# A two-layer vision tower with routed experts on one core: the last expert's results brought to their tokens by one-hot products, the other gathers started ahead of it, and each expert's results copied out within the next one's products

## The edit

It has three parts.

- **The last expert by one-hots.** `slots_dve` writes a second one-hot matrix, for expert 7 (`hot` gets an index: 0 for expert 0, 1 for expert 7). `back_rows_pe` (a new step "back" behind each "first") transposes it, ACT copies the transpose to `back` and `back_more`, and behind expert 7 `last_back_pe` multiplies it with `ye` of that expert, eight products, so that each token has its row of expert 7 in PSUM. `last_back_dve` adds it times `g_last`. `gates_dve` gets six small operations that take expert 7's share out of the gates of the gathered rows, but for rows beyond the 160th; it moves from behind the experts to between expert 0 and expert 1. Expert 7's rows are no longer stored.
- **The gathers begin early.** POOL waits for the stores of experts 0 to 6 alone. SP loads both places of layer 1's first weights behind the gathers; before, the first place was loaded during expert 7.
- **Copies in the next expert's products.** `rows_out_pe` of expert n runs in `split_first_pe` of expert n + 1, in front of its block f = 2, and `rows_out_dve` in `split_hidden_dve` of expert n + 1, behind DVE's steps at f = 2. The loops take the experts in pairs (1, 2), (3, 4), (5, 6), with 0 and 7 written out.

```diff
@@ slots_dve
-            nc.vector.scalar_tensor_tensor(hot[:, t, :], const[:, C_SLOT:], rowf[:, t, 0:1],
-                                           sel[:, t, 0:1].to_broadcast([P, CAP]), ALU.is_equal,
-                                           ALU.mult).then_inc(hot_ready, 1)
+            for i, e in enumerate((0, E - 1)):
+                nc.vector.scalar_tensor_tensor(hot[:, i, t, :], const[:, C_SLOT:], PLACE[layer][t][:, e:e + 1],
+                                               sel[:, t, e:e + 1].to_broadcast([P, CAP]), ALU.is_equal,
+                                               ALU.mult).then_inc(hot_ready, 1)
@@ gates_dve
+            st.step(nc.vector.tensor_scalar(beyond[:], rowf[:, :, E - 1], float((E - 1) * ROWS + CAP), None, ALU.is_ge))
+            st.step(nc.vector.tensor_tensor(last[:], g2[:], oh[:, :, :, E - 1], ALU.mult))
+            st.step(nc.vector.tensor_tensor(g_last[:], last[:, 0, :], last[:, 1, :], ALU.add))
+            st.step(nc.vector.tensor_tensor(g2[:], g2[:], last[:], ALU.subtract))
+            st.step(nc.vector.tensor_tensor(last[:], last[:], beyond[:].unsqueeze(1).to_broadcast([P, 2, NT]), ALU.mult))
+            st.step(nc.vector.tensor_tensor(g2[:], g2[:], last[:], ALU.add))
@@ order0 and order1: behind each "first"
+                yield "back", t
@@ new
+        LAST_BANK = (3, 4, 1, 2)
+        def last_back_dve(dve, st, layer, t):
+            dve.wait_ge(back_full, layer * NT + t + 1)
+            st.step(nc.vector.scalar_tensor_tensor(h[:, t, :], ps[:, LAST_BANK[t], 0:D], g_last[:, t:t + 1], h[:, t, :],
+                                                   ALU.mult, ALU.add))
+        def back_rows_pe(pe, layer, t):
+            pe.wait_ge(hot_ready, 2 * (layer * NT + t) + 2)
+            main_bank, more_bank = BACK_BANK[layer]
+            nc.tensor.transpose(ps[:, main_bank, t * P:(t + 1) * P], hot[:, 1, t, 0:P], ident)
+            mm = nc.tensor.transpose(ps[0:CT, more_bank, t * P:(t + 1) * P], hot[:, 1, t, P:CAP], ident)
+            if t == NT - 1:
+                mm.then_inc(T_full[ROUTE_NORM[layer]], 1)
+        def back_rows_act(act, layer):
+            main_bank, more_bank = BACK_BANK[layer]
+            act.wait_ge(T_full[ROUTE_NORM[layer]], NT + 1)
+            nc.scalar.copy(back[:], ps[:, main_bank, :])
+            nc.scalar.copy(back_more[0:CT, :], ps[0:CT, more_bank, :]).then_inc(T_taken[ROUTE_NORM[layer]], 1)
+        def last_back_pe(pe, m):
+            pe.wait_ge(m.z_taken, E + 1)
+            for t in range(NT):
+                nc.tensor.matmul(ps[:, LAST_BANK[t], 0:D], back[:, t * P:(t + 1) * P], ye[:, 1, 0, :], start=True, stop=False)
+                nc.tensor.matmul(ps[:, LAST_BANK[t], 0:D], back_more[0:CT, t * P:(t + 1) * P], ye[0:CT, 1, 1, :],
+                                 start=False, stop=True).then_inc(back_full, 1)
@@ split_first_pe
+                if f == BEHIND and before:                    # BEHIND = 2
+                    rows_out_pe(pe, m, n - 1)
@@ split_hidden_dve
+                if f == BEHIND and between is not None:
+                    between()
@@ moe_pe
+            split_first_pe(pe, m, 0, 0, before=False)
+            next_rows(1, 32)
+            pe.wait_ge(T_taken[ROUTE_NORM[L]], NT + 1)
+            split_second_pe(pe, m, 0, 0)
             with pe.Fori(0, E // 2 - 1) as it:
-                two_experts(it)
-            two_experts(E // 2 - 1, last=True)
+                split_first_pe(pe, m, 2 * it + 1, 1)
+                next_rows(0, 32 * it + 32)
+                split_second_pe(pe, m, 2 * it + 1, 1)
+                split_first_pe(pe, m, 2 * it + 2, 0)
+                next_rows(1, 32 * it + 64)
+                split_second_pe(pe, m, 2 * it + 2, 0)
+            split_first_pe(pe, m, E - 1, 1)
+            split_second_pe(pe, m, E - 1, 1)
+            rows_out_pe(pe, m, E - 1)
...
+            last_back_pe(pe, m)
@@ moe_dve
+            rows_of_next(0, 0, 16, first_rows)
+            split_hidden_dve(dve, m, 0)
+            rows_of_next(1, 1, 16)
+            gates_dve(dve, st, L)
...
+                split_hidden_dve(dve, m, 2 * it + 1, lambda: rows_out_dve(dve, m, 2 * it, 0, 32 * it + 32))
+                rows_of_next(2 * it + 2, 0, 16 * it + 32)
...
@@ moe_pool
-                pool.wait_ge(m.stored[s], 32 * (E // 2) + 32)
+                pool.wait_ge(m.stored[s], 32 * (E // 2 - s) + 32)
@@ moe_sp
             store_rows(E - 2, 0)
-            if next_blob is not None:
-                load_first(1, next_blob, 0, 0)
-                load_second(1, next_blob, 0, 0)
-            store_rows(E - 1, 1)
...
                 sp.wait_ge(gathered[NT - 1], 32)
-                load_first(1, next_blob, 1, 1)
-                load_second(1, next_blob, 1, 1)
+                sp.wait_ge(m.y_full, KD * E)
+                for s in range(2):
+                    load_first(1, next_blob, s, s)
+                    load_second(1, next_blob, s, s)
@@ norm2_dve (layer 0)
-                    combine_dve(dve, st, 0, t)
+                    gathered_dve(dve, st, 0, t)
+                    last_back_dve(dve, st, 0, t)
@@ end (layer 1)
-                combine_dve(dve, st, 1, t, out_ready)
+                last_back_dve(dve, st, 1, t)
+                gathered_dve(dve, st, 1, t, out_ready)
```

More of the change, by code:

```diff
@@ L181, in build @@
         most = sb("most", [P, 2], I32)
-        hot = sb("hot", [P, NT, CAP])
+        hot = sb("hot", [P, 2, NT, CAP])
+        back = sb("back", [P, TOK])
+        back_more = sb("back_more", [P, TOK])
+        last = sb("last", [P, 2, NT])
+        g_last = sb("g_last", [P, NT])
+        beyond = sb("beyond", [P, NT])
         xe = sb("xe", [P, 2, 2, D])
@@ L429, in order0 @@
                 yield "first", t, 0
+                yield "back", t, 0
             for step in "rT", "logit":
@@ L530, in attn0_pe @@
                     first_rows_pe(pe, 0, t)
+                elif step == "back":
+                    back_rows_pe(pe, 0, t)
         def attn0_act(act):
@@ L654, in first_rows_pe @@
         def first_rows_pe(pe, layer, t):
-            pe.wait_ge(hot_ready, layer * NT + t + 1)
+            pe.wait_ge(hot_ready, 2 * (layer * NT + t) + 1)
             if layer == 1:
@@ L660, in first_rows_pe @@
             for k in range(KD):
-                mm = nc.tensor.matmul(ps[:, FIRST_BANK + k, 0:CAP], src[:, t, k * P:(k + 1) * P], hot[:, t, :],
+                mm = nc.tensor.matmul(ps[:, FIRST_BANK + k, 0:CAP], src[:, t, k * P:(k + 1) * P], hot[:, 0, t, :],
                                       start=(t == 0), stop=(t == NT - 1))
@@ L857, in moe_pe, with next_rows @@
             m, o = main[L], over[L]
-            def two_experts(it, last=False):
-                for s in range(2):
-                    split_first_pe(pe, m, 2 * it + s, s)
-                    if not (last and s == 1):
-                        pe.wait_ge(m.x_load[1 - s], 32 * it + 32)
-                        rows_in_pe(pe, m, 1 - s)
-                    split_second_pe(pe, m, 2 * it + s, s)
-                    rows_out_pe(pe, m, 2 * it + s)
-            pe.wait_ge(cnt_ready[L], 1)
-            with pe.Fori(0, E // 2 - 1) as it:
-                two_experts(it)
-            two_experts(E // 2 - 1, last=True)
-            with pe.If(overflow(pe, L)):
+            def next_rows(s, loaded):
+                pe.wait_ge(m.x_load[s], loaded)
+                rows_in_pe(pe, m, s)
+            more = overflow(pe, L)
+            split_first_pe(pe, m, 0, 0, before=False)
+            next_rows(1, 32)
+            pe.wait_ge(T_taken[ROUTE_NORM[L]], NT + 1)
+            split_second_pe(pe, m, 0, 0)
+            with pe.Fori(0, E // 2 - 1) as it:
+                split_first_pe(pe, m, 2 * it + 1, 1)
[7 more added lines that the diff above has]
+            rows_out_pe(pe, m, E - 1)
+            with pe.If(more):
                 with pe.Fori(0, E) as e:
@@ L900, in moe_dve, with rows_of_next @@
                 dve.sem_inc(m.prod_ready, 4)
[L902 to L918 removed]
+            def rows_of_next(n, s, loaded, rows=next_rows):
+                if L == 1:
+                    dve.wait_ge(w2_load[L][s], loaded)
+                split_rows_in_dve(dve, m, n, s, wslot[:, s, :], rows)
+            rows_of_next(0, 0, 16, first_rows)
+            split_hidden_dve(dve, m, 0)
+            rows_of_next(1, 1, 16)
+            gates_dve(dve, st, L)
+            more = overflow(dve, L)
+            with dve.Fori(0, E // 2 - 1) as it:
+                split_hidden_dve(dve, m, 2 * it + 1, lambda: rows_out_dve(dve, m, 2 * it, 0, 32 * it + 32))
+                rows_of_next(2 * it + 2, 0, 16 * it + 32)
+                split_hidden_dve(dve, m, 2 * it + 2, lambda: rows_out_dve(dve, m, 2 * it + 1, 1, 32 * it + 32))
+                rows_of_next(2 * it + 3, 1, 16 * it + 32)
+            split_hidden_dve(dve, m, E - 1, lambda: rows_out_dve(dve, m, E - 2, 0, 32 * (E // 2)))
+            rows_out_dve(dve, m, E - 1, 1, 32 * (E // 2))
+            with dve.If(more):
```

(11 more changed lines are left out.)

51 lines of the change are left out of this document (20 added, 31 removed).

## The program it belongs to

```python
routing_weights, selected = top_k(x @ gate, 2)          # softmax over the two
# layer 0, expert e:  y = (silu(x @ w1[e]) * (x @ w3[e])) @ w2[e]      hidden width 1024
# layer 1, expert e:  y = gelu((layernorm(x) * ln_w[e] + ln_b[e]) @ fc1[e] + b1[e]) @ fc2[e] + b2[e]
out = sum over the token's two experts of weight * y     # layer 1: times alpha[e]
h = h + out
```

## Baseline

| | |
|---|---|
| median of 3 runs | 428.7 us (428.54 to 430.4) |
| the profiled execution's own time | 429.79 us |
| its span in the trace | 428.0 us |
| busy: PE, DVE, POOL, ACT | 356.8, 227.8, 199.2, 171.8 us |
| granted TensorE clock, mean | 0.924 of full |
| layer 0's experts on PE | 121.5 to 217.9 us |
| layer 1's experts on PE | 332.7 to 407.9 us |

### Its profile

The page is one execution under the profiler, slowest core; times in us unless marked ns, Lnnn a source line. Parts: engine busy times, 40 slices in busy tenths (PEclk is TensorE's granted clock), DMA queues, the critical chain, the costliest instruction groups (busy, mean ns, idle before and its releaser), DMA issues.

```text
span 428.0 us, 9488 instructions
## 1 busy us (share of the span) xinstructions
PE 356.8 (83%) x3404; PEld 309.0 (72%) x3404; DVE 227.8 (53%) x771; ACT 171.8 (40%) x405; POOL 199.2 (47%) x132
## 2 busy tenths in 40 slices
PE   5999999999689999999930997999975889999900
PEld 4888888887579899999920976887863777777800
DVE  1842254444535555554516407768876667776613
ACT  1145353443033444545320358776602344544300
POOL 0014802012180998988516480022587067976324
PEclk9999999999959999999995799999975899999965
DMA  8999500000016777777423500000001368787014
GB/s 289 411 429 427 228 2 27 0 26 1 2 64 230 300 285 285 260 291 302 159 75 99 197 2 0 2 2 0 27 25 38 126 229 247 247 272 273 18 41 123
DMA packets 16112, 64.84 MB, mean 152 GB/s; under 512 B 2832, under 2 KB 8272, under 8 KB 11344
## 3 DMA queue, kind: packets, MB, share of 16 engines
q1 hardware_dynamic: 14544, 60.21, 38.3%
q0 software_dynamic: 1536, 4.20, 3.1%
HBM read 54.70 MB, written 9.70 MB: 150 GB/s over the span
## 4 chain that ended last, share of the span: by engine, by line
PE 69%; DVE 10%; ACT 6%; DMA 5%; issue 4%; POOL 3%; SPq 0%; POOLq 0%; DVEq 0%; ACTq 0%
PE ps L757 11%; PE ps L759 9%; PE ps L758 9%; PE ps L459 7%; PE ps L466 4%; PE ps L515 3%; PE ps L492 3%; PE ps L1406 3%; PE ps L1194 3%; PE ps L1206 2%; PE ps L1046 2%; PE ps L1182 2%; PE ps L478 2%; POOL area_y L600 2%; DMA xe<-slots_dram 2%
## 5 line engine op out<-in xcount | busy, mean ns | idle before, releaser
L757 PE MATMUL ps<-xeT,wslot 128*128 128x160 bf16 x384 | 84.1, 240 | 6.9 <-DVE xeT L824 3.3
L758 PE MATMUL ps<-xeT,wslot 128*128 128x160 bf16 x384 | 83.7, 239 | 0.0
L940 POOL TENSOR_TENSOR area_q<-wslot 128x4096 bf16<-128x4096 f32 x8 | 56.1, 7014 | 31.5 <-DMA wslot<-blob_dram 31.5
L946 POOL TENSOR_TENSOR area_w<-wslot 128x2048 bf16<-128x2048 f32 x16 | 57.6, 3601 | 11.2 <-DMA wslot<-blob_dram 11.1
L759 PE MATMUL ps<-xeT,area_q 128*128 128x160 bf16 x256 | 55.2, 239 | 0.0
L757 PE MATMUL ps<-hid,wslot 128*128 128x160 bf16 x256 | 53.7, 233 | 0.0
L759 PE MATMUL ps<-hid,area_w 128*128 128x160 bf16 x256 | 53.6, 233 | 0.0
L758 PE MATMUL ps<-hid,wslot 128*128 128x160 bf16 x256 | 53.5, 233 | 0.0
L757 PEld LDWEIGHTS ps<-xeT,wslot 128*128 128x128 bf16 x384 | 38.6, 101 | 14.3 <-issue 6.7
L836 DVE TENSOR_TENSOR hid<-ps,hid 128x160 bf16<-128x160 f32 x128 | 39.9, 317 | 1.0
L940 POOL TENSOR_TENSOR area_w<-wslot 128x2048 bf16<-128x2048 f32 x8 | 28.8, 3600 | 21.6 <-DMA wslot<-blob_dram 13.6
(11 more groups left out here) (178 smaller groups left out, 816.4 us busy)
## 6 DMA issues: line engine op xcount, KB each, us to landing
wslot<-blob_dram SPq DMA_DIRECT2D x8, 2048.0 KB, 7.7
wslot<-blob_dram SPq DMA_DIRECT2D x16, 1024.0 KB, 5.5
wslot<-blob_dram SPq DMA_DIRECT2D x8, 1031.0 KB, 5.3
slots_dram<-hid SPq DMA_DIRECT2D x8, 544.0 KB, 12.3
slots_dram<-ye SPq DMA_DIRECT2D x16, 128.0 KB, 4.9
xe<-slots_dram SPq DMA_DIRECT2D x14, 128.0 KB, 2.1
area_x<-x_dram SPq DMA_DIRECT2D x4, 384.0 KB, 6.3
area_w<-wq_dram SPq DMA_DIRECT2D x1, 1024.0 KB, 9.2
```

What stands on the lines that cost most here:

```text
L757: nc.tensor.matmul(out, w_high[:, s, high_at:high_at + P], x_high, start=first, stop=False)
L758: nc.tensor.matmul(out, w_high[:, s, high_at:high_at + P], x_low, start=False, stop=False)
L940: nc.gpsimd.tensor_tensor(w_low1[L][:, s, :], wslot[:, s, 0:SECOND[L]], w_high[:, s, 0:SECOND[L]], ALU.subtract).then_inc(main[L].low1_rea ...
L946: nc.gpsimd.tensor_tensor(w_low2[:, s, :], wslot[:, s, o:o + KF * D], w_high[:, s, o:o + KF * D], ALU.subtract).then_inc(main[L].low2_read ...
```

## On the chip

Change in run time: -3.7%.

The changed kernel takes 413.63 us (median of five executions: 418.02, 413.4, 413.77, 413.58, 413.63); the kernel before, in the executions beside it, 430.4. The ratio is 0.963, with a 95% interval of 0.960 to 0.967. Forecast were 3.3% and 414.6 us. The first of the five, 418.02 with a span of 416.1, is the profiled one. It lies some 4.4 us above the other four, and why it does turned out to be the most instructive thing in it.

A forecast was written before the change was run, and what follows sets the result against it. TensorE, nearly full in both expert stages, empties behind each while gathers wait for the last stores; expert boundaries add waits. 9.6 (layer 0) - 1.65 + 6.15 (layer 1) = 14.1 us off 428.7: 414.6 us, range 412.5 to 417.

The forecast's parts named there:

- Layer 0's boundaries: Between layer 0's experts: PE's wait for ACT's copy goes, the transposes stay; 0.34 us gained each, VectorE's copies costing nothing.
- Layer 0's tail: Behind layer 0's experts: first gather at 213.1, PE's restart at 224.8; 9.6 us gained, including the boundaries.
- The clock: At PE's restart after layer 0's experts: 1.2 GHz again, as in the 5.5 us at that level before.
- The road to layer 1: Before layer 1's experts: the second one-hot and its transposes cost 1.65 us together; ACT's copies nothing, 0.8 at most.
- Layer 1's experts: VectorE sets the pace, its copies eating most of the boundary gain: 0.08 us net each, before two costs of 0.5.
- `gates_dve`, +0.5: Layer 1's gates, moved into expert 0, take VectorE's slack there: 0.5 us lost once, nothing to 0.9.
- Rival D: Slower: gathers beside VectorE's work are held up; 1.2 us more each takes all the gain, 1.4 gives 431; 2%.
- the 1.3 that was named as a sign of being wrong: In the profile after, gathers further than 1.3 us apart would show the forecast wrong.
- Layer 1's tail: Behind layer 1's experts: first gather at 407.1 instead of 413.25, the rest moving with it; 6.15 us gained.
- A: VectorE's copies and late weights bound layer 1's experts, which lose 4 to 5 us: 418.5 to 420; 20%.
- B: More saved: copies hide in layer 1 (5.4 us) or PE restarts at 2.4 GHz (2.75 us): 409 to 412; 15%.
- C: One tail or none moves, a wait on another store keeping both layers' gathers behind expert 7: 428 us; 3%.

The follow-up runs named there:

- `e4_wait_last_store`: The changed kernel with expert 7's rows stored too and the gathers waiting for that store again; 427.36 us, ratio 0.9937 to the kernel before.
- experiment 7: The changed kernel with layer 1's gates before expert 0's hidden blocks, plus expert 7's results and one-hots in bfloat16; 413.06 us, ratio 0.9603.
- experiment 2: On one chip again: the changed kernel unaltered (413.88 us), and with layer 1's gates moved before expert 0's hidden blocks (413.01 us).
- `e1_again`: The changed kernel with layer 1's token gates computed before expert 0's hidden blocks, run again; 413.01 us, ratio 0.9601.
- `e5_behind4`: The changed kernel, layer 1's gates before expert 0's blocks and its copies before the next expert's fifth block, not third; 410.48 us, ratio 0.954.

## Looking back

### Why the prediction was right

The mechanism was right, and the sum is close to the unprofiled executions: 14.1 us forecast; the four others have spans of 411.5 to 411.9, 16.1 to 16.5 under 428.0. The profiled execution gained 11.9, and it is the only one of the five whose stages can be read. Point by point:

- **Layer 0's boundaries.** Forecast 0.34 us each. From expert 1's first product to expert 7's the kernel before takes 70.86 us and the changed one 68.21, 0.44 for each of six, and undoing them alone cost 0.40 each. The term was a little too small. The table's second line gained 1.9 us more than forecast, but 1.3 of that is the clock in expert 0, which the forecast did not name: luck, as is the 0.96 us lost in the first line. The copies hide, as costed: PE waits for VectorE at no block of layer 0 between 135 and 207 us.
- **Layer 0's tail.** The gathers begin at 210.58, not 213.1. Expert 7 starts at 202.96 (forecast 203.9), which is 0.9 of the 2.5. The copies begin 3.94 us in (206.90), just where VectorE's count of blocks had put them, 3.93. The mis-sized term is the time from the copies' end to the gather, 4.54 in the earlier trace rows and 2.95 now: 1.6 us. It belonged to expert 7's store. That store's second issue was slow (0.68 us here, 2.13 in layer 1), and in layer 0 the gather began 3.44 us behind the issue's end (219.74), where the three other tails with that store (layer 1, and both layers of `e4_wait_last_store`) have 2.15 to 2.17, which no run explains. PE's restart came only 1.7 us ahead of the forecast (223.13 for 224.8): the extra operation of tile 0, priced as hidden, is not, with the 0.57 us that it waits for its product. VectorE starts on tile 1's rows at 218.00 without waiting for them; by the forecast's own 6.72 us from the first gather they were due at 217.3. So the next bound comes into view: expert 7's own results. `last_back_pe` was priced at 8 x 0.24 = 1.9 us from the earlier trace rows; that row counts matmul records, and a float32 product leaves two of them, here sixteen for eight products. By that row it should have been 3.8 us. Measured at full clock it is 0.31 us a record, 5.1 us in all in layer 1, and 7.2 us in layer 0, where the clock fell beneath them at 218; why a record is longer than the row's 0.24 no run shows. That 0.57 us of wait is what the products cost, and the short ones of experiment 7 got 0.15 of it back at PE's restart.
- **The clock.** Forecast low again at the restart: 0.51 in 227 to 228, 1.00 in 228 to 229, so PE had 4.9 us at 1.2 GHz behind its restart at 223.13, for 5.5 before.
- **The road to layer 1.** +1.28 us, and +1.60 and +1.16 in the two profiles of experiment 2, for 1.65. ACT's two copies there end before expert 0's first product and are hidden, as costed.
- **Layer 1's experts.** Forecast 0.46 gained; with the gates out of the way it is 0.18 (66.57 less 66.39 in `e1_again`). The boundary's gain is eaten by VectorE's chain, as forecast, and the later copies of `e5_behind4` give part of it back. `gates_dve`, +0.5 (nothing to 0.9), was priced rightly where nothing shut it out: 0.51 in the profile of `e4_wait_last_store`. What the term lacked is that beside GpSimd's splits it can be shut out, and then costs some 5 us more. Rival D named that lock, at the gathers, where it hardly showed: seven steps of gathers took 9.03 us in layer 0 and 9.18 in layer 1, 1.29 and 1.31 each. Three single steps (1.46, 1.42 and 1.44 us) are beyond the 1.3 that was named as a sign of being wrong. Each lies beside VectorE's additions of gathered rows, which took their usual 1.0 us, and is longer by 0.2 us, not by D's 1.2. I had applied the rule to descriptors alone and not the other way round, to the gate operations, which have nothing but SBUF operands and were moved beside GpSimd's splits.
- **Layer 1's tail.** 7.1 us against 5.69: again the shorter way from the store to the gather, 2.93 for 4.69.
- **The rivals.** A (the copies as the new bound) is there, but small: with the gates out of the way layer 1's experts still gained 0.18 us, where A had them lose 4 to 5. B's two conditions did not come: the copies do not hide in layer 1, and PE restarted at 1.2 GHz. What was gained beyond the forecast came mostly from the store's shorter way. C is refuted by the gathers, which leave at once; e4 is what C would have been.

### What to carry to other kernels

When operations move, ask what runs beside them in the new place: for small VectorE operations with all operands in SBUF, a long GpSimd operation is the neighbour to avoid, and the price is its length, less the slack, and then what the wait of PE does to the clock. Let a long queue (here eight gathers) wait only for what it reads, and bring the last producer's share by another way; then look for the next bound, here that share itself. Count matmul records before dividing a group's time by its count.

### What the runs showed of the hardware that was not expected

- A VectorE operation of 8 columns took 3.60 to 3.61 us beside a GpSimd operation of 3.60 us, in two of two profiled executions of the changed kernel; begun 0.01 us ahead of it, in a variant, it took 0.17. The same with a single SBUF input (sixteen of them 3.5 us longer than with a PSUM input).
- 2 us of PE idleness within layer 1's experts (waits of 1.58 and 0.52 us) went with 6 us at 1.2 GHz, 339 to 345 us. The 4.2 us of the stall went with about as much, the last 5 of it under products.
- The second issue on SP of expert 7's store (32 rows) took 0.68, 1.04, 1.24 and 2.13 us in the four tails that have one. Where expert 6's store is the last it took 0.42 to 0.43, but for one of 0.88. All other store issues took 0.33 to 0.43, but for two, of 0.70 and 1.45.
